# Layer 1 causal attention scheduled by pairs of heads, with the masks off TensorE and half of the projections inside

## The diff under test

The unit of work becomes a pair of heads, and its chunks of 512 queries are the steps; one program order, made by schedule(), is followed by all engines, in ticks of one piece of maxima and one tile of exponentials.

- A product with V takes two key tiles of two heads into the four groups of 32 output columns, in place of four key tiles of one head; a matmul with a constant 0/1 matrix (fold) adds the two and turns the result, in place of 128-wide transposes and a VectorE sum.
- The masks leave TensorE: VectorE adds the mask inside the reduction of a diagonal piece (tensor_tensor_reduce), GpSimd zeroes the upper triangle of a diagonal tile of exponentials (affine_select).
- The maxima run one chunk ahead, not two units. The split of the maxima into bf16 parts is done before they are turned, on small tiles.
- The projections of sequence 1 are done inside the attention, on the ring of banks of the maxima.
- The loads of a pair's stacks are spread over the ticks; the ring of exponentials has 12 slots, not 8; the last pair's chunks run in reverse.

The diff, cut to its core:

```diff
-UN = B * H1
+GP = H1 // 2
+PAIRS = B * GP
 TERMS = 6
-KS_ROWS = TERMS * D1
-KROWS = KS_ROWS + 3
+M_ROWS = TERMS * D1
+S_ROWS = M_ROWS + 3
 RING = 8
 SB = 3
-WR = 8
+WR = 12
 GRP = 4
-LEAD = 2
 NEG = -1e30
+TURN_LAG = 6
+EXP_LAG = 14
+PV_LAG = 4
+COPY_LAG = 2
+OUT_AFTER = 3
+PROJECT_FROM, PROJECT_STEP = 84, 6
+LOAD_FROM, LOAD_STEP = 22, 8
+CHUNKS = [(p, i) for p in range(PAIRS) for i in (range(CB) if p < PAIRS - 1 else reversed(range(CB)))]
...
-    return [(qt, s, min(CH, (qt + 1) * P - CH * s)) for qt in range(TC * i, TC * i + TC) for s in range(i + 1)]
+    return [(qt, s, min(CH, (qt + 1) * P - CH * s), h) for qt in range(TC * i, TC * i + TC) for s in range(i + 1) for h in (0, 1)]
 def exp_tiles(i):
-    return [(j, max(0, (j - TC * i) * P)) for j in range(TC * (i + 1))]
...
+def on_diagonal(i, j):
+    return j >= TC * i
+def masked_part(i, j):
+    lo = 0 if (i, j) == (0, 1) else (j - TC * i) * P
+    return lo, (j - TC * i + 1) * P
+def schedule():
+    pieces = [(c, x) for c, (p, i) in enumerate(CHUNKS) for x in max_pieces(i)]
+    tiles = [(c, x) for c, (p, i) in enumerate(CHUNKS) for x in exp_tiles(i)]
+    left = [len(max_pieces(i)) for p, i in CHUNKS]
+    first = [sum(len(exp_tiles(i)) for p, i in CHUNKS[:c]) for c in range(len(CHUNKS) + 1)]
+    out, due, opens = [], {}, {}
+    def later(tick, *item):
+        due.setdefault(tick, []).append(item)
+    for p in range(1, PAIRS):
+        for part in range(4):
+            later(sum(len(max_pieces(i)) for q, i in CHUNKS if q < p - 1) + LOAD_FROM + part * LOAD_STEP, "load", p, None, part)
+    for n in range(3 * (NC - CB)):
+        later(PROJECT_FROM + n * PROJECT_STEP, "project", CB + n // 3, None, n % 3)
+    ring = m = n = tick = 0
+    while m < len(pieces) or n < len(tiles) or due:
+        if m < len(pieces):
+            c, x = pieces[m]
+            out.append(("max", c, ring, x))
+            left[c] -= 1
+            if left[c] == 0:
+                for k, kind in enumerate(("negate", "high", "rest", "middle", "low")):
+                    later(tick + k, kind, c, ring, None)
+                later(tick + TURN_LAG, "turn", c, None, None)
+                opens[c] = tick + EXP_LAG
+            ring += 1
+            m += 1
+        if n < len(tiles):
+            c, x = tiles[n]
+            if c in opens and tick >= opens[c]:
+                out.append(("exp", c, n, x))
+                n += 1
+                if n % GRP == 0:
+                    later(tick + PV_LAG, "weigh", c, n // GRP - 1, (n - first[c]) // GRP - 1)
+                if n == first[c + 1]:
+                    later(tick + PV_LAG + COPY_LAG, "copy", c, n // GRP, None)
+                    later(tick + PV_LAG + COPY_LAG + OUT_AFTER, "out", c, None, None)
+        for kind, c, index, x in due.pop(tick, []):
+            if kind in ("turn", "out", "project"):
+                index = ring
+                ring += 1
+            out.append((kind, c, index, x))
+            if kind == "project" and x < 2:
+                for k, kind in ((3, "part1"), (4, "rest1"), (8, "part2"), (9, "rest2"), (13, "store")):
+                    later(tick + k, kind, c, index, x)
+        tick += 1
+    return out, ring
...
+        def load_head(eng, u, k, lo, hi, loaded):
+            b, h, s = u // H1, u % H1, u % RING
+            src = qk_parts[k].ap().rearrange("(r h f) t -> r h f t", r=3, f=D1)[:, h, :, (b * T + lo) // 2:(b * T + hi) // 2]
+            dst = (QD, KD)[k][:, s, lo // 2:hi // 2]
+            pieces = ((0, 3, src[0].unsqueeze(0)), (3, 5, src[1].unsqueeze(0)), (5, 6, src[2:3])) if k == 0 else (
+                (0, 3, src), (3, 5, src[0:2]), (5, 6, src[0:1]))
+            for r0, r1, x in pieces:
+                if k == 0:
+                    x = x.to_broadcast([r1 - r0, D1, (hi - lo) // 2])
+                eng.dma_start(dst[r0 * D1:r1 * D1], x).then_inc(loaded, 16)
...
+            def rows_of_maxima(c, r):
+                p, i = CHUNKS[c]
+                sp.wait_ge(bank_read, r + 1)
+                for h in range(2):
+                    sp.dma_start(QD[M_ROWS:S_ROWS, (2 * p + h) % RING, i * CH // 2:(i + 1) * CH // 2],
+                                 mrow_d[12 * h:12 * h + 12, c % 2, :]).then_inc(mrows[c % 2], 16)
...
+            def take_projection(c, r, k):
+                dve.wait_ge(bank_filled, r + 1)
+                if k == 2:
+                    add_v(c, bank[r % SB]).then_inc(bank_read, 1)
                 else:
...
+                    dve.wait_ge(p3_done, 2 * c + k - 3)
+                    nc.vector.tensor_scalar(x_of(k, c), bank[r % SB], bqk[:, k:k + 1], None, ALU.add).then_inc(bank_read, 1)
+            diagonal_read = {}
+            def reduce_piece(c, r, x):
+                qt, s, w, h = x
+                if c >= 2:
+                    dve.wait_ge(negm_ready, c - 1)
+                dve.wait_ge(bank_filled, r + 1)
+                got = pm[:, c % 2, h, qt % TC, s:s + 1]
+                if CH * s + w == (qt + 1) * P:
+                    if h in diagonal_read:
+                        dve.wait_ge(bank_read, diagonal_read[h] + 1)
+                    diagonal_read[h] = r
+                    nc.vector.tensor_tensor_reduce(out=junk[h][:, 0:w], in0=bank[r % SB][:, 0:w], in1=mask[:, CH - w:CH], scale=1.0,
+                                                   scalar=-3.0e38, op0=ALU.add, op1=ALU.max, accum_out=got).then_inc(bank_read, 1)
+                else:
+                    nc.vector.tensor_reduce(got, bank[r % SB][:, 0:w], X, ALU.max).then_inc(bank_read, 1)
...
+            def take_maxima(c, r):
+                if c >= 2:
+                    dve.wait_ge(mrows[c % 2], 32 * (c // 2))
+                dve.wait_ge(bank_filled, r + 1)
+                nc.vector.tensor_copy(mrow[:, c % 2, :], bank[r % SB][0:24, 0:P]).then_inc(bank_read, 1)
+            def take_out(c, r):
+                p, i = CHUNKS[c]
+                b, g = divmod(p, GP)
+                if c >= 2:
+                    dve.wait_ge(bank_read, OUT[c - 2] + 1)
+                elif c == 0:
+                    for k in range(3):
+                        dve.wait_ge(parts_stored[k], 32)
+                dve.wait_ge(bank_filled, r + 1)
+                got = bank[r % SB][:, 0:TC * 34].rearrange("p (t h c) -> p t h c", t=TC, h=2)
+                then(nc.vector.reciprocal(osum[:, c % 2], got[:, :, :, D1]))
+                nc.vector.tensor_tensor(O[:, b * TB + TC * i:b * TB + TC * i + TC, 2 * g:2 * g + 2, :], got[:, :, :, 0:D1],
+                                        osum[:, c % 2].unsqueeze(3).to_broadcast([P, TC, 2, D1]), ALU.mult).then_inc(bank_read, 1)
...
+            def rest(c, k):
+                n = 2 * c + k
                 pool.wait_ge(p2_done, n + 1)
                 if n > 0:
                     pool.wait_ge(p3_done, n)
-                nc.gpsimd.tensor_tensor(parts_of(k, c)[:, 2, :], ln_sq[:, k, :], parts_of(k, c)[:, 1, :], ALU.subtract).then_inc(p3_done, 1)
-            pool.wait_ge(p3_done, 2 * NC)
-            nc.gpsimd.memset(KS[KS_ROWS:KROWS, :, :], 1.0).then_inc(ones_set, 1)
+                nc.gpsimd.tensor_tensor(parts_of(k, c)[:, 2, :], x_of(k, c), parts_of(k, c)[:, 1, :], ALU.subtract).then_inc(p3_done, 1)
+            def first_rest(c, k):
+                pool.wait_ge(p1_done, 2 * c + k + 1)
+                nc.gpsimd.tensor_tensor(x_of(k, c), x_of(k, c), parts_of(k, c)[:, 0, :], ALU.subtract).then_inc(r1b_done, 1)
+            for n in range(2 * CB):
+                rest(n // 2, n % 2)
+            done = 0
+            last = (p3_done, 2 * CB)
+            for kind, c, n, x in ORDER:
+                if kind == "exp" and on_diagonal(CHUNKS[c][1], x[0]):
+                    lo, hi = masked_part(CHUNKS[c][1], x[0])
+                    part = PT[:, n % WR, lo:hi]
+                    pool.wait_ge(exp_done, n + 1)
+                    pool.wait_ge(*last)
+                    done += 1
+                    last = (masked, done)
+                    nc.gpsimd.affine_select(out=part, in_=part, pattern=[[1, hi - lo]], compare_op=ALU.is_ge, fill=0.0,
+                                            base=P - (hi - lo), channel_multiplier=-1).then_inc(masked, 1)
+                elif kind == "rest1":
+                    pool.wait_ge(*last)
+                    first_rest(c, x)
+                    last = (r1b_done, 2 * (c - CB) + x + 1)
+                elif kind == "rest2":
+                    pool.wait_ge(*last)
+                    rest(c, x)
+                    last = (p3_done, 2 * c + x + 1)
...
+            def maxima(c, r, x):
+                qt, s, w, h = x
+                p, i = CHUNKS[c]
+                if x == max_pieces(i)[0]:
+                    pe.wait_ge(first_loaded[i] if p == 0 else pair_loaded[p % GP], 192 * max(1, p // GP + (p % GP > 0)))
+                if r >= SB:
+                    pe.wait_ge(bank_read, r - SB + 1)
+                u = (2 * p + h) % RING
```

(167 more changed lines are left out.)

309 lines of the change are left out of this document (129 added, 180 removed).

## The program it belongs to

```python
def _L1_attn_ref(x, Wq, bq, Wk, bk, Wv, bv):
    B, T, C, H = (2, 1024, 128, 8)
    D = C // H
    b, t, c = x.shape                      # (2, 2048, 128)
    q = (x @ Wq.T + bq).reshape(b, t, H, D).transpose(0, 2, 1, 3)
    k = (x @ Wk.T + bk).reshape(b, t, H, D).transpose(0, 2, 1, 3)
    v = (x @ Wv.T + bv).reshape(b, t, H, D).transpose(0, 2, 1, 3)
    logits = jnp.einsum('bhqd,bhkd->bhqk', q, k) * scale
    logits = jnp.where(causal, -jnp.inf, logits)
    attn = softmax(logits, axis=-1)
    out = jnp.einsum('bhqk,bhkd->bhqd', attn, v)
    return out.transpose(0, 2, 1, 3).reshape(b, t, c)

h = _L0_tok_ref(x, ...)
h = h + _L0_attn_ref(_layernorm(h), ...)
h = h + _L0_ffn_ref(_layernorm(h), ...)
h = h + _L1_attn_ref(_layernorm(h), ...)   # the part that the change touches
h = h + _L1_ffn_ref(_layernorm(h), ...)
return h
```

## The kernel as it stood

| | |
|---|---|
| median of 3 runs | 1908.79 us (1907.53 to 1912.37) |
| the profiled execution's own time | 1911.68 us |
| its span in the profile | 1909.8 us |
| TensorE busy | 1727.9 us (90%) |
| VectorE busy | 998.9 us (52%) |
| ScalarE busy | 830.8 us (44%) |
| GpSimd busy | 160.9 us (8%) |
| mean granted TensorE clock | 0.939 |

### Its profile

One profiled execution on the slowest core, in us unless ns is written; L12 is line 12 of the kernel. 1 busy time (PEld: TensorE's weight loads), 2 busy tenths in 40 slices (PEclk: granted clock), 3 DMA queues, 4 the chain that ended last, 5 costly groups with the idle time before them and its releaser, 6 DMA issues.

```text
span 1909.8 us, 27134 instructions
## 1 busy us (share of the span) xinstructions
PE 1727.9 (90%) x8860; PEld 943.9 (49%) x8861; DVE 998.9 (52%) x2055; ACT 830.8 (44%) x1716; POOL 160.9 (8%) x153
## 2 busy tenths in 40 slices
PE   6798889999979994882999999999997999999999
PEld 3693656556469892421444444444363444444443
DVE  6552466634334443691878787778133444444443
ACT  4125323333335551501666676666732333333333
POOL 0000000000570506430000000000000000000000
PEclk9799989998989996955999999999988999999999
DMA  6000000013022321331001010100203211123200
GB/s 209 1 1 1 1 6 1 1 43 167 33 93 63 94 66 48 107 117 50 2 2 35 18 34 19 34 2 2 89 1 91 49 39 19 42 50 50 50 0 11
DMA packets 67243, 83.13 MB, mean 44 GB/s; under 512 B 9518, under 2 KB 51763, under 8 KB 65979
## 3 DMA queue, kind: packets, MB, share of 16 engines
q1 hardware_dynamic: 63042, 73.38, 13.3%
q0 software_dynamic: 4096, 8.40, 1.5%
HBM read 58.36 MB, written 23.20 MB: 43 GB/s over the span
## 4 chain that ended last, share of the span: by engine, by line
PE 78%; DVE 4%; POOL 4%; SPq 3%; issue 3%; DMA 3%; ACT 3%; DVEq 2%; POOLq 0%; ACTq 0%
PE high L1533 9%; PE low L1608 9%; PE low L1498 6%; PE low L1618 6%; PE high L1618 6%; PE high L1515 4%; PE low L1431 3%; PE high L1440 3%; SPq L428 3%; PE high L1608 3%; PE low L1256 2%; PE high L1346 2%; PE low L1515 2%; PE high L508 2%; POOL arena_c L1195 2%
## 5 line engine op out<-in xcount | busy, mean ns | idle before, releaser
L939 DVE TENSOR_REDUCE arena_c<-low 128x1 f32<-128x512 f32 (+3 forms) x640 | 353.2, 604 | 129.7 <-PE low L1498 75.4
L1012 DVE TENSOR_TENSOR arena_b<-arena_b,arena_a 128x512 f32<-128x512 f32 x256 | 176.9, 692 | 275.4 <-ACT arena_b L1173 264.6
L1158 ACT ACTIVATE arena_c<-high 128x512 f32<-128x512 f32 (+3 forms) x426 | 213.6, 535 | 77.3 <-PE high L1515 39.9
L1498 PE MATMUL low<-arena_a 96*128 96x512 bf16 (+3 forms) x640 | 236.1, 377 | 8.0 <-DMA arena_a<-qk_parts 5.5
L1173 ACT ACTIVATE arena_b<-low,arena_b 128x512 f32<-128x512 f32 x192 | 131.7, 687 | 213.8 <-PE low L1608 213.8
L1608 PE MATMUL low<-xnT,arena_a 128*128 128x512 f32 x384 | 197.1, 596 | 0.8 <-DVE arena_c L994 0.8
L1533 PE MATMUL high<-arena_c,arena_b 128*32 128x512 f32 (+3 forms) x1280 | 190.0, 539 | 5.0 <-ACT arena_c L1158 4.7
L1158 ACT ACTIVATE arena_c<-low 128x512 f32<-128x512 f32 x214 | 114.6, 535 | 126.4 <-PE low L1518 103.2
L1498 PEld LDWEIGHTS low<-arena_a 96*128 96x128 bf16 x640 | 63.4, 99 | 179.1 <-DVE arena_c L939 127.6
L1515 PE MATMUL high<-arena_a 99*128 99x512 bf16 (+3 forms) x426 | 147.3, 351 | 2.2 <-ACT arena_c L1158 2.2
L1125 ACT ACTIVATE arena_b<-low,arena_b 128x128 f32<-128x128 f32 x320 | 91.5, 369 | 110.6 <-PE low L1431 110.6
(11 more groups left out here) (271 smaller groups left out, 2420.8 us busy)
## 6 DMA issues: line engine op xcount, KB each, us to landing
arena_a<-leaf_rows SPq DMA_DIRECT2D x8, 2048.0 KB, 14.6
arena_a<-in_w SPq DMA_DIRECT2D x4, 2048.0 KB, 17.9
qk_parts<-arena_b SPq DMA_DIRECT2D x16, 384.0 KB, 3.4
arena_a<-qk_parts SPq DMA_DIRECT2D x32, 192.0 KB
xbuf<-arena_b SPq DMA_DIRECT2D x2, 2560.0 KB, 21.8
arena_b<-xbuf SPq DMA_DIRECT2D x80, 64.0 KB
ybuf<-arena_b SPq DMA_DIRECT2D x80, 64.0 KB
arena_a<-qk_parts SPq DMA_DIRECT2D x32, 128.0 KB
```

What stands on the lines that cost most here:

```text
L939: nc.vector.tensor_reduce(pm[:, u % 2, qt, s:s + 1], bank[n % SB][:, 0:w], X, ALU.max).then_inc(s1_read, 1)
L1012: nc.vector.tensor_tensor(h, h, pbc[:, c % 2, k // KF, :], ALU.mult).then_inc(weighed, 1)
L1158: nc.scalar.activation(PT[:, n % WR, q0:CH], bank[SB + n % SB][:, q0:CH], ACT.Exp).then_inc(exp_done, 1)
L1498: last = nc.tensor.matmul(out[:, 0:w], QS[0:KS_ROWS, u % RING, qt * P:(qt + 1) * P], KS[0:KS_ROWS, u % RING, CH * s:CH * s + w], start=Tru ...
```

## Measured

New time over old: 0.960, so faster.

The changed kernel takes 1831.79 us (median of 4 runs, 1828.89 to 1835.86) against 1908.16 us for the one before: ratio 0.960, 95% interval 0.957 to 0.962, so 76 us faster. That lies inside the range that was given by 0.2 us, at its slow end; its own runs spread over 7 us, so on which side of that end it fell is luck. The gain is three fifths of the 125 us that were forecast. The span of the profiled execution is 1829.8 us, 80 us under that of before.

The account below looks back on a forecast made before the run. VectorE's maxima were the floor (353 us, 0.55 a piece), with 0.69 expected: 442 + 25 lone tail + 8 projections = 475 us against about 587; with 13 us less projections ahead, about 125 us gained: 1,784 us, range 1,742 to 1,832.

Parts of the forecast that it names:

- the range that was given: Whole kernel: predicted 1,742 to 1,832 us around 1,784, with chance 0.94 of being faster.
- the 125 us that were forecast: Whole kernel: attention stage from about 587 to 475 us, plus 13 us less of projections ahead.
- two lone stretches (maxima alone at the start, exponentials alone at the end) and a hole are taken out: Layer 1's attention: the 40 us gap goes and nearly all of the lone stretches, about 45 and 60 us, is overlapped.
- VectorE's floor is 0.55 us a piece, the pace before 0.79, so I estimate 0.69: Layer 1's attention: 640 pieces at 0.69 us take 442 us; VectorE's floor is 353 us of maxima.
- the mask matmuls are the largest simple cut, at 222 ns each: TensorE in layer 1's attention: removing the mask matmuls, recorded at 222 ns each, is its largest simple cut.
- the gap goes, since loads are spread: Layer 1's attention: the 40 us gap goes, as loads are spread and maxima need only one chunk of lead.
- The end alone: End of layer 1's attention: a lone tail of 46 tiles of exponentials, forecast at 25 us.
- the stage before: Old kernel's layer 1 attention, first maximum to last output: read as about 587 us (813 to 1,400).
- The fear that GpSimd holds the products up: Products with V wait for GpSimd: with the shared ring, 0.95 us a piece, kernel 1,950 us; chance of slower 0.04.

## Review

### Why the direction was right and the gain was three fifths of the forecast

**The main cause of the gain** is the closed hole. Before, the row of maxima of the first unit stood in one DMA queue behind the stacks of units that were needed much later, and all engines waited some 40 us for it. In the trace of before the queue issues 24 loads of stacks first, then the row (L446), and TensorE starts when that has landed:

```profile
841.63 41.53 SPq L428 DMA_DIRECT2D arena_a<-qk_parts  x24
883.20 1.86 SPq L446 DMA_DIRECT2D arena_a<-arena_c  x3
896.93 0.61 PE L1515 MATMUL low<-arena_a 99*128 99x512 bf16 x1 [40.19 <-DMA arena_a<-arena_c]
```

In the old kernel with only those loads moved behind the row, the time fell by 40 us (1,908.7 to 1,868.2), about half of the change's 76. Next come the masks: with both put back on TensorE the changed kernel took 1,850.6 us, 19 more. The shorter lead is worth an estimated 15 us, from a run with the lead drawn out again by 66 ticks, which took 29 us more.

A fourth part was read in the traces alone, and no run tests it: the new grouping of the products with V. Their recorded time fell from 190.0 to 156.1 us, and from the start of each group to the next other instruction they held TensorE for 180 us before and 146 after. Once in every unit of before, the first chunk's four tiles took turns in one column group and held it for some 2.3 us, where a group of four column groups takes 1.0 (the first line is the page's of before, the others a stretch of its trace):

```profile
L1533 PE MATMUL high<-arena_c,arena_b 128*32 128x512 f32 (+3 forms) x1280 | 190.0, 539 | 5.0 <-ACT arena_c L1158 4.7
...
1028.51 2.34 PE L1533 MATMUL high<-arena_c,arena_b 128*32 128x512 f32 x8
1030.79 0.39 PE L1498 MATMUL low<-arena_a 96*128 96x512 bf16 x1
```

After, they stand side by side, and a group of the two narrower diagonal tiles of two heads, 256 and 128 columns wide, holds TensorE for 0.55 us. If those 34 us turned into time as the masks' did (528 matmuls, each 0.059 us before the next start, are 31 us, and cost 19), they are worth some 20, an estimate. Against all this, the first loads are slow and cost 13, as told below. 40 + 19 + 15 + 20 - 13 is 81, where 76 were measured; the parts come from different kernels and needn't add up.

**The step "two lone stretches (maxima alone at the start, exponentials alone at the end) and a hole are taken out" held.** The prediction put the hole at about 40 us, and the old kernel with the hole closed was just that much faster.

**The step "VectorE's floor is 0.55 us a piece, the pace before 0.79, so I estimate 0.69" was mis-sized.** The measured pace in the middle is 0.717 us a piece of maxima (279 in the 200 us from 960 to 1,160), 640 x 0.027 = 17 us more than forecast. The step took VectorE alone for the limit and left TensorE's own sum out. With 92 us of VectorE's work taken out (most reductions read half the columns), the pace only fell to 0.699 and the kernel by 12 us. With the products with V read as bf16, which takes 93 us from TensorE alone, it fell to 0.613, until the granted clock dropped. TensorE sets most of the pace, and its own sum could be read from the trace. In a stretch of full width, a group of products with V is followed by four pieces and four tiles that start 0.22 us apart:

```profile
1026.97 1.05 PE L1665 MATMUL high<-arena_c,arena_b 128*32 128x512 f32 x8
1027.96 0.39 PE L1632 MATMUL low<-arena_a 96*128 96x512 bf16 x1
1028.18 0.38 PE L1653 MATMUL low<-arena_a 99*128 99x512 bf16 x1
1028.40 0.38 PE L1632 MATMUL low<-arena_a 96*128 96x512 bf16 x1
...
1029.51 0.38 PE L1653 MATMUL low<-arena_a 99*128 99x512 bf16 x1
1029.82 0.63 PE L1665 MATMUL high<-arena_c,arena_b 128*32 128x256 f32 x8
1030.37 0.39 PE L1632 MATMUL low<-arena_a 96*128 96x512 bf16 x1
```

The products hold TensorE for 0.99 us (1,026.97 to 1,027.96), so a full-width tick costs it 0.22 + 0.22 + 0.99 / 4 = 0.69 us before anything else is done: turning the maxima, folding the outputs, waiting. The record's durations (0.38 us for a matmul that the next follows after 0.22) can't be added up; starts can. Narrower ticks cost less. An estimate over the same 200 us, which gives each instruction the distance to the next start that its kind shows when it doesn't wait (the lowest tenth of the kind), comes to 176 us for 279 pieces, 0.63 us a piece with turning and folding. So the forecast's 0.69 left 0.06 us a piece for TensorE's waits, and 0.09 stand there. The lighter VectorE took only 0.018 of them away; what the rest waits for isn't shown. VectorE's busy time, 43.0 of 50 us, is 0.62 us a piece, so the two sums alone don't tell which engine sets the pace.

A group of products in bf16 took 0.35 us until the next instruction:

```profile
1040.07 0.42 PE L1667 MATMUL high<-arena_c,arena_b 128*32 128x512 bf16 x4
1040.42 0.39 PE L1634 MATMUL low<-arena_a 96*128 96x512 bf16 x1
```

The Trainium skill, "FP8 and Floating Point Precision", section "TensorE Precision Notes", states that a true fp32 matmul is four passes through the array; by that rule an estimate for bf16 would be a quarter. The trace agrees in direction, with 0.99 against 0.35 us.

**The step "the mask matmuls are the largest simple cut, at 222 ns each" was oversized by that duration.** 528 matmuls put back cost 19 us, 36 ns each; the recorded 222 ns of one overlaps its neighbours. In the trace of before the next matmul starts 0.06 us after a mask's:

```profile
1006.53 0.22 PE L1501 MATMUL low<-arena_b 128*128 128x128 bf16 x1
1006.59 0.38 PE L1515 MATMUL high<-arena_a 99*128 99x512 bf16 x1
```

**The step "the gap goes, since loads are spread" left out the first loads.** The first chunk's eight pieces run, and then TensorE waits for the second chunk's stack. Issues of the SyncE queue and TensorE's maxima, in order of time (start, length; behind x the count):

```profile
787.72 9.25 SPq L440 DMA_DIRECT2D arena_a<-qk_parts  x12
...
797.01 1.21 SPq L427 DMA_DIRECT2D qk_parts<-arena_b  x2
...
801.55 2.90 PE L1632 MATMUL low<-arena_a 96*128 96x128 bf16 x8 [13.84 <-DMA arena_a<-qk_parts]
...
805.10 7.89 SPq L440 DMA_DIRECT2D arena_a<-qk_parts  x12
...
819.74 1.14 PE L1632 MATMUL low<-arena_a 96*128 96x512 bf16 x3 [15.29 <-DMA arena_a<-qk_parts]
```

Twelve small loads take 9.25 us to issue; only then is the second chunk stored, waited for and loaded by twelve more, and it is there at 819.7. The first eight pieces so take 18 us from their start to the next piece (801.5 to 819.7), where the forecast had 8 x 0.69 = 5.5: 13 us, read from the trace alone, since no run shortened these loads. The end alone, exponentials after the last maximum, took 30 us (1,281.7 to 1,311.8), 5 more than forecast, and the stage before was 578 us (813.8 to 1,391.6), 9 shorter than the forecast had read it. 17 + 13 + 5 + 9 is 44 of the 45 us between the forecast gain of 125 and the 80 us between the spans of the two profiled executions.

**The fear that GpSimd holds the products up was groundless.** With GpSimd's masks and the wait for them gone, and these 272 masks back on TensorE, the kernel was 9 us slower. Putting the 256 masks of the maxima back too cost 10 us more, 37 ns each; at that price the 272 would cost 10, so some 1 us at most is left for the wait, an estimate.

### What to carry to other kernels

When two engines look balanced, find the one that sets the pace by taking work from each in turn: 92 us off VectorE gave 12 us here, and 93 off TensorE gave 34, or an estimated 640 x 0.104 = 67 had its first pace lasted to the end. Estimate the floor of a busy TensorE from the starts of its instructions, not from their durations and not from its neighbour's sum, and leave room for waits above it (0.09 us a piece here). And before rebuilding a stage, look for the stretch in which nothing runs and for what its DMA queue was issuing then: a few lines there were worth about as much as the rest of this rewrite.

### What the hardware showed that was not expected

- The granted clock fell in the middle of a dense stage. With the products with V read as bf16 it went from 1.00 to 0.55, towards the lower of the two levels (1.2 of 2.4 GHz), after 1,160 us, although TensorE's recorded busy time was 95% in the 20 us before, VectorE's 95% and ScalarE's 84%. The changed kernel, which does more on TensorE, kept 1.00 through the same stretch. The four runs with bf16 products took 1,787.6, 1,792.1, 1,802.6 and 1,813.7 us at mean granted clocks of 0.938, 0.933, 0.927 and 0.921, so here taking work from TensorE cost clock, and a varying amount of it. Why it fell isn't shown.
- DMA issue was slow for many small loads on one queue: 12 loads of 16 to 48 KB took SyncE's queue 9.25 us to issue, 0.77 us each, and the next dozen 7.89 us. The second dozen fell in a stretch (800 to 820) in which the DMA engines were busy 22% of the time. ScalarE's queue issued 24 loads of its own beside it (16.16 us from 795.4); whether the two queues hold each other up isn't shown.
